# Two layers of cross-attention and feed-forward: the softmax shift goes into the turned queries by DMA instead of by a second turning

## The diff under test

The row maximum is written negated, in one fp16 number, to `mxn`; there is no second fp16 part. TensorE turns `mxn` once (`turn_m`, 128x128), VectorE copies the 16 rows that hold maxima out of the bank (`copy_shift`), and a DMA of SyncE puts them into four rows of the turned queries `qs` that pass A has already read. Pass B reads the same `qs`. The second turning, its copy, the two instructions of `shift` and the clearing of the spare columns on GpSimd are gone. `qs` has four buffers, `qx` two instead of four. The order of the pieces on all engines is new: pass A runs up to a step further ahead, and the pieces of the second feed-forward block begin in SECOND instead of LAST. Below are the parts outside the order of GpSimd and ScalarE, whose lists change in the same manner.

```diff
 QMAX = 127.0
 ODD, EVEN = 2, 1
-QR = 4
+QR = 2
+QS = 4
...
         qx = sb("qx", [128, QR, H, R], F16)
-        qsa = sb("qsa", [128, 2, G, 128], F16)
-        qsb = sb("qsb", [128, 2, G, 128], F16)
-        mx = sb("mx", [128, 2, H])
+        qs = sb("qs", [128, QS, G, 128], F16)
+        mxn = sb("mxn", [128, 2, 128], F16)
+        sht = sb("sht", [H, 2, 128], F16)
...
@@ -221,6 +225,38 @@
                 for i in range(PER):
                     sp.dma_start(kbd[R * i:R * i + R, b, i, :],
                                  ks[R * i:R * i + R, b % 2, :]).then_inc(d_kbd[b % 2], 16)
+
+            def send_shift(j):
+
+                sp.wait_ge(s_sh, j + 1)
+                if j >= QS:
+                    sp.wait_ge(s_qsa, j + 1)
+                sp.dma_start(qs[3 * HD:128:R, j % QS, :, :], sht[:, j % 2, :]).then_inc(d_sh[j % 2], 16)
+
+            send_k(0)
+            send_k(1)
+            send_k(2)
+            send_shift(0)
+            send_shift(1)
+            send_k(3)
+            send_shift(2)
+            send_k(4)
+            send_shift(3)
+            send_k(5)
+            send_shift(4)
...
+            send_shift(11)
+            send_shift(12)
+            send_shift(13)
+            send_shift(14)
+            send_shift(15)
...
 
-            def clear_shift(j):
-
-                if j >= QR:
-                    pool.wait_ge(s_qtb, j - QR + 1)
-                pool.memset(qx[:, j % QR, :, 3 * HD:3 * HD + 2], 0.0).then_inc(s_qz, 1)
-
...
+                    act.wait_ge(s_qta, j - QR + 1)
                 q = qf[:, j % 2, :].rearrange("p (h d) -> p h d", d=HD)
                 parts = qx[:, j % QR, :, :].rearrange("p h (c d) -> p h c d", d=HD)
                 act.copy(parts[:, :, 0:2, :], q.unsqueeze(2).to_broadcast([128, H, 2, HD])).then_inc(s_qhi, 1)
 
             def copy_qsa(j):
                 act.wait_ge(s_qta, j + 1)
-                if j >= 2:
-                    act.wait_ge(s_a, G * (j - 1))
-                act.copy(qsa[:, j % 2, :, :], psT[:, :].rearrange("p (g s) -> p g s", g=G)).then_inc(s_qsa, 1)
+                if j >= QS:
+                    act.wait_ge(s_b, G * (j - QS + 1))
+                act.copy(qs[:, j % QS, :, :], psT[:, :].rearrange("p (g s) -> p g s", g=G)).then_inc(s_qsa, 1)
...
@@ -655,26 +744,17 @@
                 u = G * j + g
                 dve.wait_ge(s_a, u + 1)
                 if j >= 2 and g == 0:
-                    dve.wait_ge(s_shift, j - 1)
-                dve.tensor_reduce(mx[:, j % 2, PER * g:PER * (g + 1)],
+                    dve.wait_ge(s_tm, j - 1)
+                dve.tensor_reduce(mxn[:, j % 2, g:H:G],
                                   psA[:, u % 2, 0:PER * KK].rearrange("p (i k) -> p i k", i=PER),
-                                  AX.X, ALU.max).then_inc(s_max, 1)
-
-            def shift(j):
-
-                dve.wait_ge(s_max, G * (j + 1))
-                dve.tensor_scalar(qx[:, j % QR, :, 3 * HD], mx[:, j % 2, :], -1.0, None, ALU.mult).then_inc(s_mhi, 1)
-                dve.wait_ge(s_mhi, j + 1)
-                dve.scalar_tensor_tensor(out=qx[:, j % QR, :, 3 * HD + 1], in0=mx[:, j % 2, :], scalar=-1.0,
-                                         in1=qx[:, j % QR, :, 3 * HD], op0=ALU.mult,
-                                         op1=ALU.subtract).then_inc(s_shift, 1)
-
-            def copy_qsb(j):
-                dve.wait_ge(s_qtb, j + 1)
+                                  AX.X, ALU.max, negate=True).then_inc(s_max, 1)
+
+            def copy_shift(j):
+
+                dve.wait_ge(s_tm, j + 1)
                 if j >= 2:
-                    dve.wait_ge(s_b, G * (j - 1))
-                dve.tensor_copy(qsb[:, j % 2, :, :],
-                                psT[:, :].rearrange("p (g s) -> p g s", g=G)).then_inc(s_qsb, 1)
+                    dve.wait_ge(d_sh[j % 2], 16 * (j // 2))
+                dve.tensor_copy(sht[:, j % 2, :], psT[0:H, 0:128]).then_inc(s_sh, 1)
 
...
             for t in MAIN:
-                at(x_max, t - 2, n=B)
-                at(h_max, t - 3, n=B)
-                at(x_step, t - 2, n=B)
-                at(divide, t - 1)
-                at(h_step, t - 3, n=B)
-                at(scale_q, t + 3)
-                at(h_inverse, t - 3, n=B)
-                at(x_inverse, t - 2, n=B)
                 at(x_scales, t - 2, n=B)
                 at(x_round, t - 2, n=B)
+                at(scale_q, t + 3)
+                at(divide, t - 1)
+                at(h_round, t - 3, n=B)
                 at(row_max, t + 1, 2)
-                at(h_round, t - 3, n=B)
                 at(row_max, t + 1, 3)
-                at(stats, t + 4)
-                at(shift, t + 1)
                 at(residual, t - 1)
+                at(stats_ffn, t - 1, n=B)
                 at(h_scale, t - 3, n=B)
-                at(stats_ffn, t - 1, n=B)
+                at(copy_shift, t + 1)
+                at(down_residual, t - 3, n=B)
                 at(gate_h, t - 2, n=B)
-                at(copy_qsb, t + 1)
-                at(down_residual, t - 3, n=B)
+                at(stats, t + 5)
                 at(bias_k, t + 4, n=B)
                 at(row_max, t + 2, 0)
+                at(row_max, t + 2, 1)
+                at(h_max, t - 2, n=B)
+                at(x_max, t - 1, n=B)
+                at(h_step, t - 2, n=B)
+                at(x_step, t - 1, n=B)
                 at(bias_v, t + 4, n=B)
-                at(row_max, t + 2, 1)
+                at(h_inverse, t - 2, n=B)
+                at(x_inverse, t - 1, n=B)
             for t in SECOND:
-                at(stats, t + 4)
+                at(outer_weights, t - 16, 2, n=B)
+                at(outer_weights, t - 16, 3, n=B)
+                at(row_max, t + 1, 2)
+                at(row_max, t + 1, 3)
+                at(odd_scales, t - 15, n=B)
+                at(lo_xn, t - 14, n=B)
+                at(scale_q, t + 3)
                 at(divide, t - 1)
-                at(scale_q, t + 3)
-                at(row_max, t + 1, 2)
-                at(lo_xn, t - 16, n=B)
-                at(row_max, t + 1, 3)
-                at(shift, t + 1)
-                at(copy_qsb, t + 1)
-                at(stats1, t - 14, n=B)
-                at(residual, t - 1)
+                at(copy_shift, t + 1)
+                at(stats1, t - 11, n=B)
+                at(inner_weights, t - 15, 0, n=B)
+                at(inner_weights, t - 15, 1, n=B)
+                at(outer_weights, t - 15, 0, n=B)
                 at(row_max, t + 2, 0)
                 at(row_max, t + 2, 1)
+                at(outer_weights, t - 15, 1, n=B)
+                at(inner_weights, t - 15, 2, n=B)
+                at(residual, t - 1)
+                at(inner_weights, t - 15, 3, n=B)
             for t in LAST:
-                at(inner_weights, t - 18, 0, n=B)
-                at(inner_weights, t - 18, 1, n=B)
-                at(inner_weights, t - 18, 2, n=B)
-                at(inner_weights, t - 18, 3, n=B)
-                at(residual1, t - 20, n=B)
-                at(outer_weights, t - 18, 0, n=B)
-                at(stats1, t - 14, n=B)
-                at(odd_scales, t - 17, n=B)
-                at(outer_weights, t - 18, 1, n=B)
-                at(lo_xn, t - 16, n=B)
-                at(outer_weights, t - 18, 2, n=B)
-                at(outer_weights, t - 18, 3, n=B)
+                at(outer_weights, t - 16, 2, n=B)
+                at(outer_weights, t - 16, 3, n=B)
+                at(lo_xn, t - 14, n=B)
+                at(odd_scales, t - 15, n=B)
+                at(stats1, t - 11, n=B)
+                at(residual1, t - 17, n=B)
+                at(inner_weights, t - 15, 0, n=B)
+                at(inner_weights, t - 15, 1, n=B)
+                at(inner_weights, t - 15, 2, n=B)
+                at(inner_weights, t - 15, 3, n=B)
+                at(outer_weights, t - 15, 0, n=B)
+                at(outer_weights, t - 15, 1, n=B)
 
 
         @block.tensor
@@ -1006,22 +1091,21 @@
...
 
-            def turn_q(j, reader, signal):
-                take("psT", reader, j + 1)
+            def turn_qa(j):
+                pe.wait_ge(s_qx, j + 1)
+                take("psT", s_qsa, j + 1)
                 for g in range(G):
                     mm = pe.transpose(psT[:, g * 128:(g + 1) * 128],
                                       qx[:, j % QR, PER * g:PER * (g + 1), :].rearrange("p h r -> p (h r)"),
                                       i16[:, :])
-                mm.then_inc(signal, 1)
-
-            def turn_qa(j):
-                pe.wait_ge(s_qx, j + 1)
-                pe.wait_ge(s_qz, j + 1)
-                turn_q(j, s_qsa, s_qta)
-
-            def turn_qb(j):
-                pe.wait_ge(s_shift, j + 1)
-                turn_q(j, s_qsb, s_qtb)
+                mm.then_inc(s_qta, 1)
+
+            def turn_m(j):
+                pe.wait_ge(s_max, G * (j + 1))
+                take("psT", s_sh, j + 1)
+                if j == 0:
+                    pe.wait_ge(s_mzero, 1)
```

(256 more changed lines are left out.)

100 lines of the change are left out of this document (43 added, 57 removed).

## The computation

```python
def layernorm(x): return (x - mean(x)) / sqrt(var(x) + 1e-5)          # over the last axis

def xattn(x, ctx, Wq, bq, Wk, bk, Wv, bv, Wo, bo, causal):             # 16 heads of 8
    q, k, v = heads(x @ Wq.T + bq), heads(ctx @ Wk.T + bk), heads(ctx @ Wv.T + bv)
    scores = einsum('bhqd,bhkd->bhqk', q, k) / sqrt(8)
    if causal: scores = where(key index > query index, -1e30, scores)
    return merge(softmax(scores) @ v) @ Wo.T + bo

def ffn0(x, w_gate, w_up, w_down):            # bitlinear: activations in 8 bits per row, weights in -1, 0, 1
    return bitlinear(silu(bitlinear(x, w_gate)) * bitlinear(x, w_up), w_down)

def ffn1(x, W1, b1, W2, b2, scale):           # m1, m2: outer products of some normed tokens of the batch
    h = gelu(x @ W1.T + scale * einsum('bsd,bhd->bsh', x, m1) + b1)
    return h @ W2.T + scale * einsum('bsh,boh->bso', h, m2) + b2

x = x + xattn(layernorm(x), ctx, ..., causal=True)      # x: 8 x 128 x 128, ctx: 8 x 120 x 128, float32
x = x + ffn0(layernorm(x), ...)                         # inner width 512
x = x + xattn(layernorm(x), ctx, ..., causal=False)
x = x + ffn1(layernorm(x), ...)                         # inner width 512
```

## The kernel as it stood

| | before |
|---|---|
| median of 3 runs | 171.49 us (170.97 to 171.61) |
| span of the profiled execution | 170.3 us |
| TensorE, matmuls | 146.9 us busy (86%) |
| TensorE, weight loads | 101.9 us (60%) |
| VectorE | 139.8 us (82%) |
| ScalarE | 122.6 us (72%) |
| GpSimd | 82.3 us (48%) |
| mean granted TensorE clock | 0.978 |

### One profiled run, no edit

How to read it: one execution, slowest core, us unless ns; L and a number is a source line. 1 busy time by engine, 2 the same in 40 slices (tenths; PEclk the granted TensorE clock), 3 DMA queues, 4 the chain that set the end, 5 groups by cost and what they waited for, 6 DMA issues and landing times.

```text
span 170.3 us, 4871 instructions
## 1 busy us (share of the span) xinstructions
PE 146.9 (86%) x1554; PEld 101.9 (60%) x1554; DVE 139.8 (82%) x467; ACT 122.6 (72%) x277; POOL 82.3 (48%) x194
## 2 busy tenths in 40 slices
PE   0558699999999998989898696988999968999983
PEld 0205464666757675757565454647776646888882
DVE  6635766687989999999999999989888639989991
ACT  0354487677899999998889897988877652863631
POOL 7199852628646464545546372724250348563000
PEclk9999999999999999999999999999999996599999
DMA  5992121120111111100000000000000000000011
GB/s 135 305 369 74 37 50 29 38 56 18 45 29 33 29 33 30 29 6 0 0 6 0 4 0 4 4 0 4 0 4 0 4 2 4 0 19 28 18 37 31
DMA packets 5776, 6.44 MB, mean 38 GB/s; under 512 B 1527, under 2 KB 4855, under 8 KB 5751
## 3 DMA queue, kind: packets, MB, share of 16 engines
q1 hardware_dynamic: 4608, 5.08, 10.3%
q10 hardware_dynamic: 1143, 1.05, 2.3%
HBM read 3.64 MB, written 0.52 MB: 24 GB/s over the span
## 4 chain that ended last, share of the span: by engine, by line
PE 56%; DVE 12%; POOL 12%; issue 10%; ACT 5%; DMA 2%; DVEq 0%; POOLq 0%; ACTq 0%
PE psO L1068 6%; PE psB L1151 6%; PE psB L1053 6%; PE psA L1038 5%; PE psX L1160 4%; PE psT L1012 3%; PE psA L1036 3%; DVE mx L659 3%; POOL hid L281 3%; PE psO L979 3%; POOL rs L258 3%; PE psK L1077 2%; PE psB L1049 2%; DMA watt<-w_att 2%; PE psK L979 2%
## 5 line engine op out<-in xcount | busy, mean ns | idle before, releaser
L659 DVE TENSOR_REDUCE mx<-psA 128x4 f32<-128x480 f32 x64 | 40.2, 651 | 3.2 <-PE psA L1038 2.8
L465 ACT ACTIVATE pt<-psB 120x512 f32<-120x512 f32 x64 | 36.0, 602 | 4.8 <-PE psB L1053 4.5
L256 POOL TENSOR_SCALAR ve<-mv 128x1 f32<-128x1 f32 x24 | 5.4, 223 | 42.3 <-DVE mv L611 41.4
L1053 PEld LDWEIGHTS psB<-qsb,kbd 128*120 128x120 f16 x256 | 21.2, 133 | 5.3 <-DVE qsb L676 1.3
L1053 PE MATMUL psB<-qsb,kbd 128*120 128x128 f16 x256 | 23.5, 220 | 0.3 <-DVE qsb L676 0.2
L1038 PE MATMUL psA<-kbd,qsa 128*128 128x480 f16 x64 | 22.4, 381 | 1.1 <-DVE gate L769 1.1
L1068 PE MATMUL psO<-pt,vx 120*9 120x128 f32 x512 | 20.4, 274 | 0.0
L405 ACT ACTIVATE xn<-x,nm,rs 128x128 f32<-128x128 f32 x24 | 12.1, 504 | 6.7 <-POOL nm L261 6.5
L1068 PEld LDWEIGHTS psO<-pt,vx 120*9 120x9 f32 x512 | 10.6, 89 | 7.0 <-issue 4.5
L258 POOL TENSOR_TENSOR rs<-ve,mhalf 128x1 f32<-128x1 f32 x24 | 13.6, 568 | 2.0
L1012 PE MATMUL psT<-i,qx 128*128 128x128 f16 x128 | 13.0, 226 | 1.3 <-POOL qx L310 1.2
(11 more groups left out here) (121 smaller groups left out, 385.1 us busy)
## 6 DMA issues: line engine op xcount, KB each, us to landing
kbd<-ks SPq DMA_DIRECT2D x32, 60.0 KB, 2.0
wf<-w_ffn SPq DMA_DIRECT2D x1, 768.0 KB, 10.2
wf<-w_ffn SPq DMA_DIRECT2D x1, 512.0 KB, 10.5
out<-x SPq DMA_DIRECT2D x8, 64.0 KB, 1.6
x<-x_in SPq DMA_DIRECT2D x1, 384.0 KB, 8.8
ctxt<-ctx_t SPq DMA_DIRECT2D x1, 360.0 KB, 6.8
bias<-bias_row ACTq DMA_DIRECT2D x1, 320.5 KB, 7.5
watt<-w_att ACTq DMA_DIRECT2D x1, 256.0 KB, 3.9
```

Of the source, the lines that this page charges most:

```text
L465: act.activation(pt[:, u % PR, :], psB[0:KK, u % 2, :], ACT.Exp).then_inc(s_exp, 1)
L659: dve.tensor_reduce(mx[:, j % 2, PER * g:PER * (g + 1)], psA[:, u % 2, 0:PER * KK].rearrange("p (i k) -> p i k", i=PER), AX.X, ALU.max).th ...
L1053: mm = pe.matmul(psB[0:KK, u % 2, i * 128:(i + 1) * 128], kbd[:, b, i, lg * KK:(lg + 1) * KK], qsb[:, j % 2, g, :], start=ly == 1, stop=Tr ...
```

## Forecast, written ahead of the run

VectorE was taken to set the pace from 40 to 105 us, with the order of waits counting from 105 to 138 us. Terms 4 + 1 + 4 - 1 = 8 us gained gave 163.5 us, range 157 to 169 us.

## On the chip

Change in run time: +3.0%.

| | before | after |
|---|---|---|
| median | 171.31 us | 176.28 us |
| ratio of the two | | 1.0297, 95% interval 1.0254 to 1.0339 |
| span of the profiled execution | 170.3 us | 174.0 us |
| VectorE busy | 139.8 us | 136.4 us |
| TensorE busy | 146.9 us | 147.1 us |

What follows compares the result with a forecast made beforehand.

Steps and rivals of the forecast that it cites:

- VectorE's saving: Attention steps: 6.7 to 10.5 us net less VectorE work, about 0.5 us a step; 4 us counted on the path.
- 1 us from TensorE: Attention steps: four turns fewer and one more per step on TensorE, counted as 1 us gained given overlap of loads.
- VectorE's idle time before the end: Last attention steps: two batches of the last feed-forward layer start inside them, filling 4 of 6.4 us idle before 138 us.
- 1 us for the start: Start: the shift's DMA, nearest transfer 2.0 us, has nothing to hide it there; charged as 1 us lost.
- The stretch 40 to 105 us: Most steps of layer 0: VectorE sets the pace, busy 61.27 of 65 us against 60.19 for TensorE.
- The named danger: Six short layer 1 steps: DMA loop becomes longest chain, 2.0 us each, 12 us lost, about 175 us; slower 0.07.

## Review

### Why the prediction was wrong

The prediction was a gain of 8 us, to 163.5 us: 4 us from VectorE's saving, 1 us from TensorE, 4 us of VectorE's idle time before the end filled, less 1 us for the start; measured was a loss of 5.0 us, 171.31 to 176.28 us.

**The main cause.** The new order of the pieces ahead of the loops made the start late: the first copy of a step's attention values on ScalarE (a step is the attention of one layer and one batch) moved from 35.62 to 40.03 us, 4.41 us, while the other stages together gave back 0.7 us of span. With only the start moved back toward the old order, and mechanism and loops as after the change, the kernel took 171.96 us, where before took 171.34 us in the same session (ratio 0.9950, 0.9906 to 0.9994, which rests on the lower half of its executions); with a part of that moved back, 173.68 us (1.0116, 1.0063 to 1.0169); after the change it is 176.28 us (1.0297). So by the times the start carries the loss. Part of it shows directly: the turn of x now stands ahead of the second projection on TensorE and waits 5.92 us for the DMA of the identity matrices, where before the second projection filled that time. With that projection and the first one of queries put back in front, the first copy came 2.0 us earlier, at 38.06 us. How the rest of the 4.41 us divides is open: in the execution profiled after, the identity also came 1.4 us later than in the one before (the turn of x that waits for it started at 12.13 and 10.69 us), on unchanged transfers, and up to that much may be that execution's and not the order's.

**The start was sized at 1 us, for one exposed DMA.** It measured 4.41 us. The charge looked at the new transfer and not at the new order of the lists. Three other pieces stand in the chain of work of the start after: the wait for the identity; the turn of the third queries, which stands ahead of the first pass B (the scores computed again, for the exponential) and waits 1.90 us for GpSimd; and the scaling of the weights, 2.23 us on ScalarE ahead of the first exponential. What the second and third cost was not measured one by one. The transfer of the first shift was also held in SyncE's own order: its copy was done at 27.74 us and it was issued at 30.45 us, behind the key transfers of the third batch; yet no wait of the first pass B for it is listed.

**VectorE's saving was right in size, but its 4 us on the path did not come.** This is the term that missed by most: the stages from step 0 to step 9, which hold those 4 us, became 1.37 us longer (2.61 longer, then 1.24 shorter). The instructions taken out measured 13.4 us and the new copy 3.2 us, 10.2 us net, where 6.7 to 10.5 were forecast. In the new order with the old mechanism and its buffers put back, the steps 5 to 9 took 33.15 us, and with the new mechanism 31.16 us: 0.50 us a step, as forecast. But the old mechanism in the old order took 32.40 us. The new order that hides the DMA costs time itself, which the sum did not hold: with the new order and the old mechanism the kernel took 183.66 us, 1.0713 of before, and with the new mechanism in the old order 183.2 us, 1.0688. Either half alone loses 12 us, and the two together 5 us; neither could be judged without the other.

**In the first steps it was TensorE that set the pace.** The stretch 40 to 105 us looked bound by VectorE, 61.27 of 65 us, but TensorE was at 60.19. In three early steps of the kernel before and of the kernel after (columns: stretch, length, then busy us of TensorE, its weight loads, VectorE, ScalarE, GpSimd):

```profile
42.50:68.08 25.58, 25.05 (x290) 17.04 (x289) 24.13 (x87) 24.24 (x53) 14.19 (x34) 1.00 0.13 33
```

```profile
47.68:74.89 27.21, 26.59 (x281) 17.29 (x280) 24.19 (x81) 24.90 (x54) 15.58 (x33) 1.00 0.14 34
```

TensorE is busy 98% in both. Followed back through these steps, the chain of work that ended last lies on TensorE for some 19 us in both, and on VectorE for 0.7 us before and 4.5 us after. TensorE had nine instructions fewer and 1.54 us more to do, and these steps became 1.63 us longer; VectorE's relief could not show. The prediction's 1 us saved on TensorE came out as nothing: 146.9 us busy before, 147.1 after. One source is seen: from the start of eight value matmuls to the next piece 0.34 us pass, from that of sixteen in a row 0.56 us, and the new order splits runs. With those runs joined again the values took 20.6 us instead of 22.5 us, but the time, 1.0260 of before (1.0235 to 1.0284), did not separate from 1.0297 (1.0254 to 1.0339). What else lengthens the early steps stays open.

**Filling VectorE's idle time before the end came near its number by luck.** From the last copy of attention values to the end it takes 29.28 us instead of 32.88 us, 3.6 of the 4 us forecast. But the granted TensorE clock in that stretch was 0.88 before and 1.00 after. The run with a part of the start put back has the same instructions there as the kernel after, and at a granted clock of 0.89 it took 31.70 us. So at a like clock the new order of the end is worth about 1.2 us, an estimate from these three traces, and the clock 2.4 us, which the forecast did not have. And the second feed-forward block's pieces now stand in the last attention steps, and steps 9 to 15 take 30.42 us instead of 28.90 us; whether it is these pieces that lengthen them was not tried.

**The named danger, the DMA in the short steps of layer 1, was not the cause.** The forecast saw 12 us lost if the way from the row maximum through the DMA to pass B became the longest chain of six steps. No wait for the shift's DMA is listed in the trace after. With each shift sent twice, one after the other, the kernel took 179.83 us, only 3.6 us more, with 1.8 us of the longer trace in the short steps of layer 1. In the old order the danger is real: with the mechanism alone these steps took 36.13 us instead of 28.90 us, and their chain of work runs six times through the DMA, 9.7 us in all. The whole transfer, from the end of the copy to the pass B that waits for it, took 1.7 to 1.8 us there (copy done at 26.55 us, pass B at 28.33 us; 125.60 and 127.28 us later on). The Trainium skill, "DMA: Bandwidth & Descriptors", section "Anatomy of one DMA — SWDGE (gpsimd) path", gives some 2 us of fixed cost, most of it the confirmation of the write, for the path issued by GpSimd; this case's SyncE transfer of 4 KB inside the chip's buffers comes out a little below that.

### What to carry to other kernels

When a change comes with a new order, price the order by itself, the start first: walk each engine's list up to the first step and ask at each piece which DMA or engine it will wait for and what stood there to fill the wait. A small DMA in place of a second turning pays only if the consumer stands a full transfer, 1.7 us here, behind the producer in the list; put in place in the old order it lost 12 us here. Where two engines are both over 90% busy in a stretch, split the stretch into steps before taking the one with the larger sum as the bound.

### What was not expected of the hardware

- The time of the same matmuls depends on their order. From start to the next piece, sixteen value matmuls in a row took 0.56 us and eight 0.34 us, so each break of a run cost about 2 x 0.34 - 0.56 = 0.12 us.
- In the new order with the old mechanism, one of the sixteen first shift instructions on VectorE (the one that writes the negated maximum, once a step) (128x16) took 3.02 us, the others 0.20 to 0.42 us. It ran from 34.38 to 37.40 us, beside a clearing of 128x1920 on GpSimd that ended at 37.35 us. In the kernel before, a VectorE copy of 128x2 took 2.44 us and ended at 20.35 us, beside the same clearing, which ended at 20.33 us. That the clearing held them is suggested by these two cases and was not tested.
- The same transfers do not land at the same time in each execution: the turn of x that waits for the identity started at 10.69, 12.13, 12.39 and 10.66 us in four traces (before, after, the start put back in part and further).
